# A perceiver block on one core: two head groups mixed in one go, and a new place and time for the context's load

## The chip, the cores and the metric

The kernel runs on one core of a Trainium2 chip. The metric is the device time of one execution, in microseconds, as the median of some executions. The core has five engines that run their own queues in order and wait for each other by semaphores: TensorE (PE in the profile, its weight loads PEld), VectorE (DVE), ScalarE (ACT), GpSimd (POOL) and SyncE (SP), which here only issues DMAs.

## The reference, cut to what matters

A perceiver block: cross attention of 128 queries per batch (2 batches, 512 features, 16 heads of 32) over 2048 context rows, then self attention, then a feed-forward product with inputs and weight quantised in blocks of 32. The softmax of the cross attention is taken over the axis of the queries (axis 2).

```python
x = x + cross(layernorm(x), ctx, Wq, bq, Wkv, bkv, Wo, bo)
#   q = x @ Wq + bq;  k, v = split(ctx @ Wkv + bkv);  s = q @ k.T / sqrt(32)
#   out = softmax(s, axis=2) @ v;  out @ Wo + bo
x = x + self_attention(layernorm(x), Wq, Wk, Wv, Wo, bo)
x = x + mx_quantised_linear(layernorm(x), weight, bias)
```

## The kernel before, in words

The context is worked through in 8 units of 512 rows (4 for each batch). A unit has 16 slots, so there are 128 slots, numbered g; below, "slot 5" is the slot g with g % 16 = 5 of some unit. A slot belongs to one group of four heads (m = 0 to 3, slots 4m to 4m + 3) and one tile of 128 context rows (t = 0 to 3). Four slots of one group are a quarter q (32 in all). In each slot the engines do:

- TensorE: `scores` (line 828, three matmuls of 256 columns: keys and queries are split in a high and a low part, in three planes), then a piece of the projection of the next keys or values where `PLAN` has one (every second slot), and behind the fourth slot of a quarter `mix(q - 1)`, the product of the exponentials with the values (line 835, 16 products with 32 columns of weights each, which are 32 matmuls in the trace).
- VectorE: the drain of a value piece, the maximum of the scores (line 1382), the low part of a key piece (`drain_K`, line 1179), the low part of a context chunk (`turned_low`, line 1170), the reciprocal of the sums, the turn of a context chunk (`turn`, line 1165), a step of the weight's quantisation (`QUANT_AT`), and steps of the self attention of batch 0.
- ScalarE: four exponentials (line 689), then the high part of a key piece (`split_K`, line 573) and of a context chunk (`split_turned`, line 565).
- GpSimd: the values scaled by the reciprocals (`scale`, line 493), once for each quarter.
- SyncE: its queue is written out by hand, slot by slot: the key copies (`move_keys`, line 381 for the six of the high part, line 386 for the two of the low part), the context's load (`reload_raw`, line 365, four DMAs), the queries' copies, and some weights.

`PLAN` puts the key pieces of unit u in slots 8 and 12 of unit u - 1 (groups 0 and 1) and in slots 0 and 4 of unit u itself (groups 2 and 3). It puts the value pieces of unit u + 1 in slots 2, 6, 10 and 14. A key piece is 12 matmuls of 512 columns (lines 756 to 758), a value piece 12 more (lines 766 to 768); the scores of a group need its key copies to have landed. The value piece of slot 2 waits for `turned_lo`, the low parts of all four chunks of its unit.

The context of unit u + 2 goes through `raw` (one buffer of 8 KB in each partition, loaded by 32-row blocks), is turned chunk by chunk into `ctx_turned` by VectorE in slots 6, 8, 10 and 12 of unit u, split by ScalarE in the same slots into `ctxT_hi`, and its low part is left in `ctxT_lo`, in the place of `ctx_turned`, two slots later. The load of the unit after that is issued in slot 12, behind the last turn. `ctx_turned`, `ctxT_hi` and `ctxT_lo` have two buffers, by units.

`k_lo`, the low part of a key piece on its way to the planes of `kS`, has one buffer: VectorE's `drain_K` waits for the copies of the piece before. `ex` has two buffers, by quarters: `exps` of quarter q waits for mix q - 2. The first memory of `ex` holds the key and value weights at the start.

Behind the slots is the tail: the self attention of batch 1 and the feed-forward product of both batches. There TensorE runs ten dummy products (`keep_clock`, line 774, 20 matmuls) between the product of batch 0 (`ffn(0)`) and the transposes of batch 1 (`quant_T(1)`, line 872), which wait for VectorE's quantisation of batch 1 (its last step at line 1141).

## Time and profile before

| what | us |
|---|---|
| median of 3 runs | 344.73 (343.72 to 346.34) |
| the profiled execution | 343.61 |
| its span, from the first to the last instruction | 341.9 |
| TensorE busy | 332.0 (97%) |
| VectorE busy | 254.6 (74%) |
| ScalarE busy | 249.1 (73%) |
| GpSimd busy | 49.2 (14%) |

The profiled execution is a little under the median of the runs. The span lies 1.7 us below its time: what lies around the first and the last instruction. The slots take the stretch from about 38 to 302 us, the tail the rest. A busy matmul is not TensorE at its peak, since matmuls overlap: their distance from start to start is what the queue costs.

### The profile page before, as it was taken

Reading aid. Unit: us, or ns where it says so; the run is one execution under the profiler, and the core shown is the slowest. Engines: PE = TensorE matmul, PEld = TensorE weight load, DVE = VectorE, ACT = ScalarE, POOL = GpSimd, SP = SyncE. Lnnn points to the kernel's source line nnn. Section 1 sums busy time; section 2 is a strip of 40 time slices with the busy share of each in tenths; the row PEclk is TensorE's granted clock in tenths of the full one; section 3 lists DMA queues with packets and bytes.
Section 4 is the critical chain, followed back from the end, with each engine's and each line's share of the span. In section 5 each row is a group of like instructions: output and inputs, shape, how many; then the busy total and the mean of one; then the engine's idle time right before and its main releaser. Section 6 shows DMA issues by size and latency. Waiting matters only on the chain.

```text
span 341.9 us, 7427 instructions
## 1 busy us (share of the span) xinstructions
PE 332.0 (97%) x2576; PEld 265.3 (78%) x2576; DVE 254.6 (74%) x453; ACT 249.1 (73%) x1163; POOL 49.2 (14%) x60
## 2 busy tenths in 40 slices
PE   6999999999999999999999999999999999899896
PEld 6888788888888888888886788688788888635555
DVE  2969859975987797787868997578655755648892
ACT  3456479985998699877995699787899898944300
POOL 8000032111112012100120121111111111200000
PEclk9999999999999999999999999999999999999999
DMA  7997931496359634994396459583643444840001
GB/s 257 291 281 201 199 66 35 113 200 141 93 125 209 152 88 119 204 235 116 80 222 201 127 168 198 134 280 79 196 114 94 99 102 115 272 157 1 2 0 61
DMA packets 43814, 49.78 MB, mean 146 GB/s; under 512 B 5112, under 2 KB 25344, under 8 KB 43648
## 3 DMA queue, kind: packets, MB, share of 16 engines
q1 hardware_dynamic: 43760, 49.30, 56.7%
q8 instruction: 20, 0.33, 0.4%
q14 instruction: 18, 0.15, 0.2%
q10 hardware_dynamic: 16, 0.00, 0.0%
HBM read 23.60 MB, written 0.52 MB: 71 GB/s over the span
## 4 chain that ended last, share of the span: by engine, by line
PE 89%; DVE 4%; ACT 3%; DMA 2%; issue 1%; POOL 0%; SPq 0%
PE score L828 14%; PE att L835 9%; PE proj L766 8%; PE proj L768 8%; PE proj L767 8%; PE proj L758 8%; PE proj L757 8%; PE proj L756 8%; ACT ex L689 2%; PE score L802 2%; DMA raw<-in_ctx 2%; PE att L774 1%; PE proj L991 1%; PE score L1012 1%; PE att L1012 1%
## 5 line engine op out<-in xcount | busy, mean ns | idle before, releaser
L689 ACT ACTIVATE ex<-score,negmax 128x128 f32<-128x128 f32 x512 | 181.1, 392 | 41.2 <-DVE negmax L1382 40.8
L689 ACT ACTIVATION_READ_ACCUMULATOR ex<-score,negmax 128x1 f32 x512 | 118.6, 232 | 0.0
L1382 DVE TENSOR_REDUCE negmax<-score 128x4 f32<-128x512 f32 x128 | 85.9, 679 | 27.1 <-PE score L828 26.9
L493 POOL TENSOR_TENSOR vn<-v,rsums 128x512 f32<-128x512 f32 x31 | 33.9, 1095 | 230.9 <-DVE rsums L1390 230.9
L766 PE MATMUL proj<-wkv_hi,ctxT_hi 128*128 128x512 f32 (+1 forms) x144 | 53.5, 371 | 0.0
L768 PE MATMUL proj<-wkv_hi,ctxT_lo 128*128 128x512 f32 (+1 forms) x144 | 53.2, 369 | 0.0
L767 PE MATMUL proj<-wkv_lo,ctxT_hi 128*128 128x512 f32 (+1 forms) x144 | 53.1, 369 | 0.0
L758 PE MATMUL proj<-ctxT_hi,wkv_lo 128*128 128x512 f32 x120 | 47.5, 396 | 0.0
L756 PE MATMUL proj<-ctxT_hi,wkv_hi 128*128 128x512 f32 x120 | 47.5, 396 | 0.0
L757 PE MATMUL proj<-ctxT_lo,wkv_hi 128*128 128x512 f32 x120 | 47.5, 396 | 0.0
L835 PE MATMUL att<-ex,vn 128*32 128x128 f32 x1024 | 34.8, 276 | 0.8 <-POOL vn L493 0.8
L828 PE MATMUL score<-q1S,kS 128*128 128x256 f32 x192 | 35.0, 302 | 0.3 <-ACT ex L689 0.3
L828 PEld LDWEIGHTS score<-q1S,kS 128*128 128x128 f32 x192 | 27.5, 188 | 8.6 <-issue 6.2
L828 PEld LDWEIGHTS score<-q0S,kS 128*128 128x128 f32 x192 | 28.1, 188 | 6.5 <-issue 2.6
L828 PE MATMUL score<-q0S,kS 128*128 128x256 f32 x192 | 31.8, 288 | 0.5 <-ACT ex L689 0.5
L1179 DVE SCALAR_TENSOR_TENSOR k_lo<-proj,bk_col,k_hi 128x512 fp32r<-128x512 f32 x28 | 20.9, 748 | 15.1 <-DMA kS<-k_lo 9.6
L835 PEld LDWEIGHTS att<-ex,vn 128*32 128x32 f32 x1024 | 25.9, 109 | 6.6 <-DVE vn L1423 1.5
L768 PEld LDWEIGHTS proj<-wkv_hi,ctxT_lo 128*128 128x128 f32 x144 | 27.0, 188 | 5.1
L766 PEld LDWEIGHTS proj<-wkv_hi,ctxT_hi 128*128 128x128 f32 x144 | 27.0, 188 | 4.2 <-DVE v L1192 0.4
L767 PEld LDWEIGHTS proj<-wkv_lo,ctxT_hi 128*128 128x128 f32 x144 | 27.0, 188 | 3.9
L1165 DVE STREAM_TRANSPOSE ctx_turned<-raw 128x512 f32<-128x512 f32 x28 | 29.6, 1065 | 0.0
L758 PEld LDWEIGHTS proj<-ctxT_hi,wkv_lo 128*128 128x128 f32 x120 | 22.6, 188 | 5.4
(251 smaller groups left out, 416.0 us busy)
## 6 DMA issues: line engine op xcount, KB each, us to landing
kS<-k_hi SPq DMA_DIRECT2D x120, 64.0 KB, 2.1
kS<-k_hi SPq DMA_DIRECT2D x60, 128.0 KB, 2.4
kS<-k_lo SPq DMA_DIRECT2D x58, 128.0 KB, 2.3
raw<-in_ctx SPq DMA_DIRECT2D x28, 256.0 KB, 5.1
raw<-in_ctx SPq DMA_DIRECT2D x1, 1024.0 KB, 5.3
v<-in_L_xattn_Wq SPq DMA_DIRECT2D x1, 1024.0 KB, 9.4
ex<-in_L_xattn_Wkv SPq DMA_DIRECT2D x1, 1024.0 KB, 10.0
fw<-in_L_ffn_weight SPq DMA_DIRECT2D x4, 256.0 KB, 7.1
```

Of the source, the lines that this page charges most:

```text
L493: nc.gpsimd.tensor_tensor(vn[:, q % 2].rearrange("p t (j d) -> p t j d", j=HG), v[:, u % 2, :, m * P:(m + 1) * P].rearrange("p t (j d) -> ...
L689: ins = nc.scalar.activation(ex[:, q % 2, t, j], score[t][:, j * TQ:(j + 1) * TQ], ACT.Exp, bias=negmax[:, t, j:j + 1], accum_out=sums[:, ...
L756: nc.tensor.matmul(bank[:], wkv_hi[:, c, w], ctxT_hi[:, par, c], start=c == 0, stop=False)
L757: nc.tensor.matmul(bank[:], wkv_hi[:, c, w], ctxT_lo[:, par, c], start=False, stop=False)
L758: ins = nc.tensor.matmul(bank[:], wkv_lo[:, c, w], ctxT_hi[:, par, c], start=False, stop=c == C - 1)
L766: nc.tensor.matmul(bank[:, cols], ctxT_hi[:, par, c, k], wkv_hi[:, c, w], start=c == 0, stop=False)
L767: nc.tensor.matmul(bank[:, cols], ctxT_hi[:, par, c, k], wkv_lo[:, c, w], start=False, stop=False)
L768: ins = nc.tensor.matmul(bank[:, cols], ctxT_lo[:, par, c, k], wkv_hi[:, c, w], start=False, stop=c == C - 1)
L828: ins = nc.tensor.matmul(score[t][:, plane * TQ:(plane + 2) * TQ], kS[:, m, plane, k], qS[b][:, m, plane], start=plane == 0, stop=True, sk ...
L835: ins = nc.tensor.matmul(att[b][D * j:D * j + D, m * TQ:(m + 1) * TQ], vn[:, q % 2, t, j * D:(j + 1) * D], ex[:, q % 2, t, j], start=False ...
L1165: nc.vector.transpose(ctx_turned[:, u % 2, c].rearrange("p (j d) -> p j d", d=D), chunk_raw[:, c]).then_inc(turned, 1)
L1382: nc.vector.tensor_reduce(negmax[:, t], score[t][:].rearrange("p (j q) -> p j q", j=HG), AX.X, ALU.max, negate=True).then_inc(maxed, 1)
```

## The change

- Up to quarter 28 two mixes run together behind the fourth slot of each even quarter (`mix(q - 2)`, `mix(q - 1)`), none behind the odd ones. `ex` gets a third buffer for it.
- `raw` gets two buffers, and lies in the place of `ctxT_hi` (its buffer n under buffer n of `ctxT_hi`). The context's load for unit u + 2 is issued in slot 5 of unit u, behind the key copies of slot 4, and waits for the last projection that reads `ctxT_hi` of unit u. Two turns stand in slot 11 and two in slot 12, two splits in slot 13 and two in slot 14 (each waits for all four turns), two low parts in slot 15 and two in slot 16, which is slot 0 of the next unit.
- `k_lo` gets two buffers, so `drain_K` waits for the copies of the piece before the last.
- `bias_rows` has two rows; the feed-forward's bias is loaded into the first of them behind the last drain, and TensorE and VectorE wait for it.
- The slots of the quantising steps change, one of the weight's four turns goes from slot 80 to 81, and six dummies stand in the tail instead of ten.

The diff, cut:

```diff
--- before.py
+++ after.py
@@ -36,6 +36,9 @@
 ROUND = 1.25 * 2.0 ** 20
 NEXT = 1.0 + 2.0 ** -23
 PLANES = 3
+
+EX = 3
+PAIRED = 28
...
@@ -73,8 +76,16 @@
 PLAN = plan_pieces()
 
 
-TURN = {slot_of(u, 0, 6 + 2 * c): (c, u + 2) for u in range(UNITS - 2) for c in range(C)}
-LOW_BEHIND = 2
+RELOAD, TURN = 5, {11: (0, 1), 12: (2, 3)}
+HIGH, LOW = {13: (0, 1), 14: (2, 3)}, {15: (0, 1), 16: (2, 3)}
+LAST_TURN = SLOTS * (UNITS - 2)
+
+
+def chunks_at(table, g):
+    return [(c, g2 // SLOTS + 2) for g2 in (g // SLOTS * SLOTS, g // SLOTS * SLOTS - SLOTS)
+            if 0 <= g2 < LAST_TURN for c in table.get(g - g2, ())]
+
+
 PROLOGUE = ([("T", c, 0) for c in range(C)] + [("K", m, 0) for m in range(C)]
             + [("V", t, 0) for t in range(3)])
 ORDER = PROLOGUE + [PLAN[g] for g in sorted(PLAN)]
@@ -86,10 +97,10 @@
 
 
 QUANT_STEPS = 11
-QUANT_IN = (0, 1, 2, 3, 4, 5, 7, 9, 15)
-QUANT_SLOTS = [g for g in range(3, 74) if g % SLOTS in QUANT_IN or g > 61][:QUANT_STEPS * C]
-
-WEIGHT_TURN = (78, 80, 82, 83)
+QUANT_IN = (2, 3, 4, 5, 6, 7, 8, 10, 14)
+QUANT_SLOTS = [g for g in range(3, 74) if g % SLOTS in QUANT_IN or g > 64][:QUANT_STEPS * C]
+
+WEIGHT_TURN = (78, 81, 82, 83)
...
-        raw = sb("raw", [P, UT, E])
+
+        with ExitStack() as until_turned:
+            raw = until_turned.enter_context(nc.sbuf_tensor("raw", [P, 2, UT, E], F32))
         ctxT_hi = sb("ctxT_hi", [P, 2, C, UK], F32R)
         with ExitStack() as until_split:
             ctx_turned = until_split.enter_context(nc.sbuf_tensor("ctx_turned", [P, 2, C, UK], F32))
...
-        k_lo = sb("k_lo", [P, UK], F32R)
+        k_lo = sb("k_lo", [P, 2, UK], F32R)
...
-        ex = sb("ex", [P, 2, UT, HG, TQ])
+        ex = sb("ex", [P, EX, UT, HG, TQ])
...
-        bias_rows = sb("bias_rows", [P, 3, E])
+        bias_rows = sb("bias_rows", [P, 2, E])
...
-        wo_sb = (over_q[:], raw[:])
+        wo_sb = (over_q[:], raw[:, 0])
...
-        blocks_raw = raw[:].rearrange("p t (q r) -> p (t q) r", r=P)
-        natural_raw = raw[:].rearrange("p t (m k) -> p t k m", k=C)
-        chunk_raw = raw[:].rearrange("p t (q a k) -> p k (t q) a", k=C, a=D)
+        blocks_raw = [raw[:, par].rearrange("p t (q r) -> p (t q) r", r=P) for par in range(2)]
+        natural_raw = raw[:, 1].rearrange("p t (m k) -> p t k m", k=C)
+        chunk_raw = [raw[:, par].rearrange("p t (q a k) -> p k (t q) a", k=C, a=D) for par in range(2)]
...
+            def last_use(u):
+                return max(NUM["K", C - 1, u], NUM["V", UT - 1, u]) + 1
+
             def reload_raw(u):
                 if u == 1:
                     sp.wait_ge(piece, NUM["T", C - 1, 0] + 1)
                 else:
-                    sp.wait_ge(turned, turned_at(C - 1, u - 1))
+                    sp.wait_ge(piece, last_use(u - 2))
                 for i in range(HG):
-                    sp.dma_start(blocks_raw[head_rows(i)], ctx_blocks[u % UNITS_PER_B, u // UNITS_PER_B, i]
+                    sp.dma_start(blocks_raw[u % 2][head_rows(i)], ctx_blocks[u % UNITS_PER_B, u // UNITS_PER_B, i]
                                  ).then_inc(ctx_loaded, 16)
...
-                        sp.dma_start(kS[first:first + 2 * D, m, plane].bitcast(F32), k_lo[rows].bitcast(F32)
+                        sp.dma_start(kS[first:first + 2 * D, m, plane].bitcast(F32), k_lo[rows, K_NUM["K", m, u] % 2].bitcast(F32)
...
-            sp.dma_start(raw[:], context(0)).then_inc(first_loaded, 16)
+            sp.dma_start(raw[:, 1], context(0)).then_inc(first_loaded, 16)
...
-            for n, row in enumerate((xbkv[E:2 * E], xbo, fb)):
+            for n, row in enumerate((xbkv[E:2 * E], xbo)):
...
             move_queries(0, q_hi_places[4:], q_hi[:, 0])
-            reload_raw(2)
             sp.wait_ge(cols_ready, 2)
             for i in range(HG):
                 sp.dma_start(weight_blocks[head_rows(i)], fW_blocks[i]).then_inc(fw_loaded, 16)
             for g in range(ALL_SLOTS):
+                if g % SLOTS == RELOAD:
+                    u = g // SLOTS
+                    if u + 2 < UNITS:
+                        reload_raw(u + 2)
+                    elif u + 2 == UNITS:
+                        sp.wait_ge(piece, last_use(u))
+                        sp.dma_start(wo_sb[1], weight(xWo)).then_inc(w_loaded["o", 1], 16)
                 if g in PLAN and PLAN[g][0] == "K":
                     move_keys(*PLAN[g][1:])
-                if g in TURN:
-                    c, u = TURN[g]
-                    if c == C - 1 and u + 1 < UNITS:
-                        reload_raw(u + 1)
-                    if c == C - 1 and u + 1 == UNITS:
-                        sp.wait_ge(turned, turned_at(c, u))
-                        sp.dma_start(wo_sb[1], weight(xWo)).then_inc(w_loaded["o", 1], 16)
...
+
+            sp.wait_ge(drained, len(ORDER))
+            sp.dma_start(bias_rows[:, 0], fb.partition_broadcast(P)).then_inc(fb_loaded, 16)
             sp.wait_ge(done["final"], 1)
...
             def split_turned(c, u):
-                act.wait_ge(turned, turned_at(c, u))
+                act.wait_ge(turned, turned_at(C - 1, u))
                 nc.scalar.activation(ctxT_hi[:, u % 2, c], ctx_turned[:, u % 2, c], ACT.Copy).then_inc(turned_hi, 1)
 
...
-                if t == 0 and q >= 2:
-                    act.wait_ge(mixed, B + q - 1)
+                if t == 0 and q >= EX:
+                    act.wait_ge(mixed, B + q - EX + 1)
                 for j in range(HG):
-                    ins = nc.scalar.activation(ex[:, q % 2, t, j], score[t][:, j * TQ:(j + 1) * TQ], ACT.Exp,
+                    ins = nc.scalar.activation(ex[:, q % EX, t, j], score[t][:, j * TQ:(j + 1) * TQ], ACT.Exp,
                                                bias=negmax[:, t, j:j + 1], accum_out=sums[:, q % 2, t, j:j + 1])
...
                     split_K(*PLAN[g][1:])
-                if g in TURN:
-                    split_turned(*TURN[g])
+                for c, u in chunks_at(HIGH, g):
+                    split_turned(c, u)
                 if g == NORM_T_OUT:
...
-                                           vn[:, q % 2, t, j * D:(j + 1) * D], ex[:, q % 2, t, j],
+                                           vn[:, q % 2, t, j * D:(j + 1) * D], ex[:, q % EX, t, j],
...
                 if b == 0:
-                    nc.tensor.matmul(bank[:, cols], ident[:], bias_rows[:, 2, cols], start=True, stop=False)
+                    pe.wait_ge(fb_loaded, 16)
+                    nc.tensor.matmul(bank[:, cols], ident[:], bias_rows[:, 0, cols], start=True, stop=False)
...
                 if t == UT - 1 and q:
-                    mix(q - 1)
+                    if q <= PAIRED and q % 2 == 0:
+                        mix(q - 2)
+                    if q > PAIRED or q % 2 == 0:
+                        mix(q - 1)
...
-            keep_clock(10, att[1], xt_filler)
+            keep_clock(6, att[1], xt_filler)
...
             def turn(c, u):
                 if c == 0:
                     dve.wait_ge(ctx_loaded, 16 * HG * u)
-                    if u >= 2:
-                        dve.wait_ge(piece, max(NUM["K", C - 1, u - 2], NUM["V", UT - 1, u - 2]) + 1)
-                nc.vector.transpose(ctx_turned[:, u % 2, c].rearrange("p (j d) -> p j d", d=D), chunk_raw[:, c]
+                nc.vector.transpose(ctx_turned[:, u % 2, c].rearrange("p (j d) -> p j d", d=D), chunk_raw[u % 2][:, c]
                                     ).then_inc(turned, 1)
...
                 n, bank = K_NUM["K", m, u], bank_of["K", m, u]
                 if u:
-                    _, m1, u1 = K_ORDER[n - 1 if n > C else 2]
-                    dve.wait_ge(k_moved[m1], k_moved_at(u1))
-                    ins = nc.vector.scalar_tensor_tensor(k_lo[:], bank[:], bk_col[:, m:m + 1],
+
+                    if n != C + 1:
+                        _, m1, u1 = K_ORDER[n - 2]
+                        dve.wait_ge(k_moved[m1], k_moved_at(u1))
+                    ins = nc.vector.scalar_tensor_tensor(k_lo[:, n % 2], bank[:], bk_col[:, m:m + 1],
                                                          k_stage(m, u).bitcast(F32), ALU.add, ALU.subtract)
                 else:
...
-                if g - LOW_BEHIND in TURN:
-                    turned_low(*TURN[g - LOW_BEHIND])
+                for c, u in chunks_at(LOW, g):
+                    turned_low(c, u)
                 if t == 0 and q:
                     dve.wait_ge(exped, UT * q)
                     nc.vector.reciprocal(rsums[:, (q - 1) % 2], sums[:, (q - 1) % 2]).then_inc(summed, 1)
-                if g in TURN:
-                    turn(*TURN[g])
+                for c, u in chunks_at(TURN, g):
+                    turn(c, u)
...
-            nc.vector.tensor_tensor(xt[:, 1], self_bank[1][:], bias_rows[:, 2], ALU.add).then_inc(done["rows_kept"], 1)
+            dve.wait_ge(fb_loaded, 16)
+            nc.vector.tensor_tensor(xt[:, 1], self_bank[1][:], bias_rows[:, 0], ALU.add).then_inc(done["rows_kept"], 1)
```

## Rows read from the trace of the kernel before

**Rows 1.** The page: granted clock in 40 slices (section 2), the chain by engine (section 4).

```profile
PEclk9999999999999999999999999999999999999999
...
PE 89%; DVE 4%; ACT 3%; DMA 2%; issue 1%; POOL 0%; SPq 0%
```

**Rows 2.** Waits over the whole span: who waited for whom, us, times, longest.

```profile
DVE k_lo L1179 <- DMA kS<-k_lo: 9.6, 5, 2.5
...
PE score L828 <- ACT ex L689: 0.9, 2, 0.5
```

**Rows 3.** The chain in order of time, slots 22 to 24: start us, us, what.

```profile
78.69 0.70 PE score L828 x6
...
82.19 0.35 PE score L828 x3
...
82.54 1.01 PE att L835 x32
...
83.55 0.56 PE score L828 x3
```

**Rows 4.** Timeline of TensorE's last mixes: start us, us, engine, line, operation.

```profile
298.40 1.08 PE L835 MATMUL att<-ex,vn 128*32 128x128 f32 x32 [0.79 <-POOL vn L493]
...
301.33 0.86 PE L835 MATMUL att<-ex,vn 128*32 128x128 f32 x24
```

**Rows 5.** Timeline of the tail around the dummies.

```profile
330.39 4.48 PE L774 MATMUL att<-wdT,ident 128*128 128x256 f32 x20
...
332.70 0.69 DVE L1141 SCALAR_TENSOR_TENSOR xn<-ex,small 128x512 f32<-128x512 f32 x1
...
334.49 0.41 PEld L872 LDWEIGHTS proj<-ident,xn 128*128 128x128 f32 x2
```

**Rows 6.** Timeline: the end of slot 20's keys, their split, the values of slot 34.

```profile
78.53 0.86 PE L828 MATMUL score<-q0S,kS 128*128 128x256 f32 x6
...
78.79 0.69 ACT L573 ACTIVATE k_hi<-proj,bk_col 128x512 fp32r<-128x512 f32 x1 [0.56 <-PE proj L758]
...
103.91 0.39 PE L766 MATMUL proj<-wkv_hi,ctxT_hi 128*128 128x512 f32 x1
```

**Rows 7.** Timeline of SyncE: six key copies, and four loads of the context.

```profile
170.31 2.90 SPq L365 DMA_DIRECT2D raw<-in_ctx  x4
...
216.77 3.73 SPq L381 DMA_DIRECT2D kS<-k_hi  x6
```

**Rows 8.** DMAs, single issues from 172.6 and 184.0: KB, us to landing; then all of `raw`.

```profile
raw<-in_ctx SPq DMA_DIRECT2D x1, 256.0 KB, 5.7
...
over_planes<-in_L_attn_Wq SPq DMA_DIRECT2D x1, 1024.0 KB, 6.2
...
DMA to landing us min/median/max: 3.4/5.2/7.8
```

**Rows 9.** VectorE and ScalarE at work: timeline, and at the end the chain.

```profile
26.83 4.08 DVE L1165 STREAM_TRANSPOSE ctx_turned<-raw 128x512 f32<-128x512 f32 x4
...
33.60 2.18 ACT L565 ACTIVATE ctxT_hi<-ctx_turned 128x512 fp32r<-128x512 f32 x4
...
128.25 0.25 DVE L1390 RECIPROCAL rsums<-sums 128x16 f32<-128x16 f32 x1 [0.38 <-ACT ex L689]
...
130.23 0.75 DVE L1179 SCALAR_TENSOR_TENSOR k_lo<-proj,bk_col,k_hi 128x512 fp32r<-128x512 f32 x1 [0.23 <-ACT k_hi L573]
...
130.89 0.68 DVE L1382 TENSOR_REDUCE negmax<-score 128x4 f32<-128x512 f32 x1
...
247.63 0.70 DVE negmax L1382
...
248.35 1.50 ACT ex L689 x8
```

**Rows 10.** The chain in unit 4: the output projection, and the local projections.

```profile
180.91 1.72 PE att L859 x4
...
206.28 1.78 PE att L885 x16
```

More of the change, by code:

```diff
@@ L209, in perceiver_block @@
         ex_f = ex[:].rearrange("p n t j q -> p (n t j q)")
-        wkv_raw = ex_f.rearrange("p (c n) -> p c n", c=C)
+        wkv_raw = ex_f[:, 0:2 * C * E].rearrange("p (c n) -> p c n", c=C)
         wq = v[:, 1]
@@ L279, in perceiver_block @@
         wkv_loaded = [sem(f"wkv_loaded{n}") for n in range(C)]
-        rows_loaded, abo_loaded, fw_loaded = (sem(n) for n in ("rows_loaded", "abo_loaded", "fw_loaded"))
+        rows_loaded, abo_loaded, fw_loaded, fb_loaded = (sem(n) for n in ("rows_loaded", "abo_loaded", "fw_loaded", "fb_loaded"))
         w_loaded = {(n, b): sem(f"w_{n}{b}_loaded") for n in ("o", "q", "k", "v") for b in range(B)}
@@ L351, in k_stage @@
             if u == 0:
-                return (k_hi[:, 0], k_hi[:, 1], k_lo[:], q1_lo[:].rearrange("p c q -> p (c q)"))[m]
+                return (k_hi[:, 0], k_hi[:, 1], k_lo[:, 0], q1_lo[:].rearrange("p c q -> p (c q)"))[m]
             return k_hi[:, K_NUM["K", m, u] % 2]
@@ L526, in _ @@
                     pool.wait_ge(xn_ready, B)
-                    pool.wait_ge(rows_loaded, 16 * 3)
+                    pool.wait_ge(rows_loaded, 16 * 2)
                     for b in range(B):
@@ L1223, in _ @@
                                         ALU.subtract).then_inc(q_low_placed, 1)
-            dve.wait_ge(rows_loaded, 16 * 3)
+            dve.wait_ge(rows_loaded, 16 * 2)
             for t in range(3):
```

## The prediction

> **What bounds the kernel now.** The page comes first, its chain of work that ended last: TensorE holds 89% of it, at full granted clock throughout [rows 1]. The waits say the same from the other side: in the whole span TensorE's score matmuls waited 0.9 us for ScalarE's exponentials, in two times [rows 2]. So in the 128 slots TensorE is simply full: a microsecond taken from its queue is a microsecond of the time, as long as nothing else becomes late. The same view has the wait that two `k_lo` buffers remove, VectorE for the copies of the low key part, 9.6 us in five times [rows 2]; TensorE did not wait behind it, so I give its removal 0 us.
>
> Next the chain in order of time, for what a mix costs inside the queue. Two slots of scores without a mix between them take 0.70 us. With a mix between them the same six matmuls and the mix take 0.35 + 1.01 + 0.56 = 1.92 us [rows 3]. One mix therefore costs 1.92 - 0.70 = 1.22 us. Its body alone is smaller: 32 matmuls last 1.08 us and 24 last 0.86 us [rows 4], so eight more cost 0.22 us and 32 cost 0.88 us. The remaining 0.34 us is what going from 128-column weights to 32-column weights and back costs.
>
> **The change part by part.** *Pairs.* Mixes 0 to 27 run as 14 blocks of two; 14 of the 28 goings to and fro disappear: 14 x 0.34 = 4.8 us. If a second mix right behind the first paid its entry again, this would be 0; rows 4 show a run of groups at one steady pace, so I take 4.8. The third `ex` buffer only keeps ScalarE from waiting for a later mix: `exps` of group q needs mix q-3, which stands ahead of that group's own scores in TensorE's queue. 0 us.
>
> *Dummies.* The ten dummies run from 330.39 for 4.48 us as 20 matmuls; VectorE's last step for batch 1 ends at 332.70 + 0.69 = 333.39, and the weights of the transposes behind the dummies load only at 334.49 [rows 5]. TensorE, not VectorE, is late there, by 1.1 us. Six dummies take 12 of 20 matmuls, so they end about 1.8 us earlier, before 333.39; VectorE is late next. Gain: 1.1 less a hand-over of some 0.1, so 1.0 us. It cannot be more; it is 0 or a loss only if the clock fell in the short idle time, and the granted clock is full in every slice of the tail [rows 1].
>
> *The new path of the context.* `raw` now has the place of `ctxT_hi`, so unit u+2's load cannot start before TensorE has used unit u's last keys (slot 4). Before, it was issued behind slot 12's turn for a first turn in slot 6 of the next unit, and nothing waited for it. I count from E, the end of slot 4's key matmuls, to the values of unit u+2 in slot 18 (slot 2 of the next unit), which need all four low parts.
>
> TensorE's own work in between, before: from 78.53 to 103.91, 25.38 us [rows 6]. It holds three single mixes (3 x 1.22); after, it holds one pair (2 x 0.88 + 0.34 = 2.10): 25.38 - 3.66 + 2.10 = 23.8 us.
>
> The context's path: ScalarE begins to copy the high keys at E + 0.26 and takes 0.69 us [rows 6], SyncE follows 0.07 later: E + 1.0. Its six high copies take 3.73 us to issue, 0.62 each [rows 7]; with the two low ones 5.0: the four loads start at E + 6.0. They take 2.90 us to issue, the last of them starts 2.3 after the first [rows 7], and it lands 5.7 us later [rows 8]: E + 14.0. That load of before also followed key copies, so I take it; the quickest and slowest landings of any load into `raw` were 3.4 and 7.8 [rows 8], so the bounds are E + 11.7 and E + 16.1. A piece takes 2.80 us, from 79.39 to 82.19 [rows 3]; TensorE reaches slot 11's scores after three pairs of scores and three pieces, 10.5 us, and VectorE has their maximum by about E + 12.0. So it stands some 2 us waiting for the load, with the rest of its queue, the maxima, behind it.
>
> From the landing VectorE works without a gap. Four turns are 4.0 us (4.08 for four) [rows 9]. Then, at 0.6 to 0.66 from start to start (a low key part at 130.23, the next maximum at 130.89) [rows 9]: the maxima of 12 to 16 (5 x 0.6), one low key part 0.66, one value drain 0.6, the quantising step of slot 14 0.5 (an estimate: as long as a maximum, or shorter), a reciprocal 0.2 (128.25 and its row), and four low parts, three at 0.6 and the last at 0.68. Together 4.0 + 3.0 + 0.66 + 0.6 + 0.5 + 0.2 + 2.5 = 11.5 us. ScalarE's branch runs beside it: after 4 turns, a maximum and a reciprocal (4.8), the maximum of 13 starts; the exponentials start 0.72 later and last 1.5 [rows 9], two splits are half of 2.18 [rows 9], then again 1.5 and 1.1, and VectorE's last low part 0.7: 4.8 + 0.72 + 1.5 + 1.1 + 1.5 + 1.1 + 0.7 = 11.4. Both give E + 25.5. TensorE wants the values at E + 23.8 (the added wait of ScalarE for all four turns costs nothing by itself, since slot 13's exponentials come after them anyway). **Stall: about 1.7, with hand-overs 1.8 us per unit.**
>
> Bounds: with the landing at E + 11.7 VectorE starts on its own time and the floor is what follows slot 14's values: drain 0.6, maximum 0.6, two low parts 1.2, maximum 0.6, two low parts 1.28 and a hand-over 0.25 make 4.5 against TensorE's 0.70 + 2.80 + 0.70 = 4.2, so 0.3. With E + 16.1 it is 3.9.
>
> Which units pay: unit 0's load is free after slot 2, with no keys to copy ahead of it, so only the floor, 0.3. Units 1, 2 and 3 pay 1.8 each, 5.4. In unit 4 TensorE also has the output projection, 2 x 1.72, and the local projections, 1.78 [rows 10], so it needs the values 5.2 us later; but the 1 MB load of slot 68 (landed after 6.2 us [rows 8]) now stands right ahead of the context's on SyncE, and the normalisation stands between the turns. The landing is then between E + 14.7 and E + 20.9; I take E + 17, which gives E + 29.5 against 29.0 and some 0.7 us with hand-overs (0 to 4). In unit 5 TensorE has more of batch 0's self attention on its side than in unit 4, and no weight is loaded ahead of the context: 0. Sum of the stalls: 0.3 + 5.4 + 0.7 = 6.4 us.
>
> *The rest.* The quantising steps move to slots where VectorE idles; the weight's turn moves from slot 80 to 81, since 80 now has two low parts; the last bias row is loaded behind the last drain, in the slots, and used at the end of the tail, so the two waits for it find it there; without that cover they would cost a load's 3.4 to 7.8 us. SyncE's new wait in slot 5, for a piece already drained, is over when it comes; behind its four loads stand slot 8's key copies, which start up to 1 us later and are wanted eight slots on. 0 each.
>
> Sum, against the profiled execution's 343.6 us: -4.8 - 1.0 + 6.4 = +0.6, so 344.2. That execution lies 1.1 below the median of the runs, 344.73; on the median's scale the sum gives 345.3. I say 345.0, **no change that can be told**: a measurement of this kernel tells about 1% (3.4 us) from nothing.
>
> **The rivals.** *The load is in time.* If the landing is 2 us quicker, only the floor stays, in four units 1.2 us: 343.6 - 5.8 + 1.2 = 339.0, 340.1 on the median's scale, faster by over 1%. For it: the median landing of 5.1 to 5.2 is shorter than mine [rows 8]; against it: the load now follows eight copies and is followed by eight more. 0.24.
>
> The Trainium skill, "DMA: Bandwidth & Descriptors", section "Anatomy of one DMA — SWDGE (gpsimd) path", prices a transfer at 2.0 us plus its bytes at 436 GB/s, fitted on the other kind of queue. An estimate by that page for the last 256 KB is 2.6 us, which would land the context at E + 10.9 and leave the floor alone, the time of the rival above; the row of 5.7 us disagrees. 0.06 for it.
>
> *The load is later still (the other side).* Place: the landing of the context in units 1 to 3, which the copies on both sides of it stretch. From 0.9 us per unit on (3 x 0.9 = 2.7, on top of 0.6) the time is over 1% above that of before; at 1.6 it is 344.2 + 4.8 = 349.0. For it: the slowest landing of 7.8 [rows 8]; against it: loads of before already lay between copies. 0.18.
>
> *Pairs save nothing*, because a mix pays its entry each time: 343.6 - 1.0 + 6.4 = 349.0. Against it: the steady pace in rows 4. 0.07.
>
> **How the numbers follow.** My forecast has 0.45, and its own range is 342 to 348. Faster is the load in time and the page's rule, 0.24 + 0.06 = 0.30; slower is the late load and the vain pairs, 0.18 + 0.07 = 0.25; the forecast is the 0.45 between. The range goes from 340.0, where only the floor stalls, to 349.5, where the load is late by half of its upper bound.
>
> **What would show it.** In the profile after: blocks of 64 mixing matmuls, 14 of them, with plain six-score runs of 0.70 us where a mix was; a wait of TensorE for VectorE's low parts, 1 to 3 us each, ahead of the values of slots 34, 50 and 66; VectorE's turns of slot 11 waiting for the DMA into `raw`; in the tail the transposes right behind VectorE at no wait for dummies. The forecast is wrong if the first turn does not wait for the load, if TensorE's values do not wait for the low parts, or if the mixing blocks keep 1.22 us for each mix.

## The result, and the profile after

The changed kernel takes 350.34 us (median, 349.65 to 350.68), the kernel before 345.29 in the same comparison: ratio 1.0155, with the interval 1.0127 to 1.0182. It is slower by 1.5%, and lies above the forecast's range of 340.0 to 349.5. The profiled execution took 349.65 us with a span of 347.9, 6.0 more than the span before.

The page of the changed kernel: granted clock, the chain by engine, one group of instructions, the context's loads.

```profile
PEclk9999999999999999999899999999999999999999
...
PE 60%; DVE 16%; DMA 10%; SPq 5%; ACT 5%; issue 3%; POOL 0%; ACTq 0%
...
L1185 DVE STREAM_TRANSPOSE ctx_turned<-raw 128x512 f32<-128x512 f32 x28 | 28.7, 1067 | 11.1 <-DMA raw<-in_ctx 11.1
...
raw<-in_ctx SPq DMA_DIRECT2D x28, 256.0 KB, 5.9
```

Before, TensorE held 89% of the chain [rows 1]. Now it holds 60%; VectorE, the DMAs, SyncE's queue and ScalarE have most of the rest, and VectorE's turns stood 11.1 us waiting for the loads into `raw`. The waits of TensorE (who waited for whom: us, times, longest):

```profile
PE proj L784 <- DVE ctxT_lo L1190: 2.9, 3, 1.6
PE proj L774 <- DVE k_lo L1201: 1.9, 2, 1.1
...
PE score L846 <- ACT ex L707: 1.4, 3, 0.5
PE att L903 <- ACT outT L629: 1.1, 1, 1.1
PE att L943 <- ACT xn L665: 0.9, 1, 0.9
...
PE att L890 <- DVE xn L1138: 0.7, 1, 0.7
```

Before, only the 0.9 for the exponentials was there [rows 2]. The values (line 784) wait for the low context parts, as forecast, but in units 0 to 2 alone (0.3, 1.0 and 1.6 us). In unit 3 TensorE stands 1.1 us for a low key part in slot 64, and comes to the values of slot 66 at 174.98, when the low parts have just ended (174.78). The other rows are new too, and none of them was in the forecast: keys that wait for a low key part, and three steps of batch 0's self attention that wait for VectorE or ScalarE.

The chain in order of time shows where it begins. First unit 1 (E, the end of slot 4's keys, is at 78.60), then unit 3 (E at 147.27), then unit 4 (E at 183.38): start us, us, what.

```profile
86.72 5.57 DMA raw<-in_ctx
...
92.32 2.10 DVE ctx_turned L1185 x2
...
102.23 1.24 DVE ctxT_lo L1190 x2
...
103.61 0.47 PE proj L784
...
155.50 8.15 DMA raw<-in_ctx
...
171.21 0.43 PE proj L774
...
174.98 0.42 PE proj L784
...
189.48 0.55 SPq L458
...
192.13 9.43 DMA raw<-in_ctx
```

The last of the four loads needs 5.57 us in unit 1, 8.15 in unit 3 and 9.43 in unit 4. Ahead of unit 4's stands the 1 MB weight of slot 68 (line 458), which the forecast knew. Ahead of unit 3's stands another 1 MB, the output projection's weight of slot 50, which it did not count. SyncE's timeline shows it (queue, line, operation, number of issues):

```profile
147.26 0.44 SPq L455 DMA_DIRECT2D over_q<-in_L_xattn_Wo  x1
148.29 3.87 SPq L397 DMA_DIRECT2D kS<-k_hi  x6
152.21 1.23 SPq L402 DMA_DIRECT2D kS<-k_lo  x2
153.48 2.65 SPq L381 DMA_DIRECT2D raw<-in_ctx  x4
```

From such rows comes this table. A unit's stall is its time from E to the next E, less what the kernel before needed (32.91 us in units 0 to 3, 40.03 in unit 4, 37.12 in unit 5), plus the 0.72 that its two pairs save (2 x 0.36, below).

| unit | load landed | values began | E to next E | stall | forecast |
|---|---|---|---|---|---|
| 0 | in time | E + 24.2 | 32.71 | 0.5 | 0.3 |
| 1 | E + 13.7 | E + 25.0 | 33.45 | 1.3 | 1.8 |
| 2 | E + 15.2 | E + 26.8 | 35.21 | 3.0 | 1.8 |
| 3 | E + 16.4 | E + 27.7 | 36.11 | 3.9 | 1.8 |
| 4 | E + 18.2 | E + 31.7 | 41.66 | 2.4 | 0.7 |
| 5 | in time | E + 30.1 | 37.64 | 1.2 | 0 |

In unit 6 a wait of before is gone (-0.4). The stalls come to 11.9 us where the forecast had 6.4. With 14 pairs at -0.36 (-5.0), the dummies (-1.1) and slots that began 0.3 later, that gives +6.1; the spans differ by 6.0. The stalls are what is left of E to next E when the pairs' saving is taken out, so this says that nothing else grew, and not what each stall waited for.

The tail, from the timeline: the dummies, VectorE's last step, and the transposes behind both.

```profile
337.57 2.75 PE L792 MATMUL att<-wdT,ident 128*128 128x256 f32 x12
...
339.88 0.69 DVE L1163 SCALAR_TENSOR_TENSOR xn<-ex,small 128x512 f32<-128x512 f32 x1
...
340.62 0.51 PE L890 MATMUL proj<-ident,xn 128*128 128x128 f32 x2 [0.30 <-DVE xn L1163]
```

The dummies now end at 340.32, ahead of VectorE's step at 340.57, and the transposes follow that at once. Before, they followed the dummies [rows 5].

### The profile page after: what moved, and what is told of

Same layout as the page of the kernel before. It is cut to its first block, busy times and chain, and to the rows that moved or that the text cites. A ratio compares the mean times of both kernels' runs of the same rounds, so it can differ in the third digit from the quotient of the medians.

```text
span 347.9 us, 7404 instructions
## 1 busy us (share of the span) xinstructions
PE 329.9 (95%) x2568; PEld 265.6 (76%) x2568; DVE 254.5 (73%) x453; ACT 249.0 (72%) x1163; POOL 50.2 (14%) x60
## 4 chain that ended last, share of the span: by engine, by line
PE 60%; DVE 16%; DMA 10%; SPq 5%; ACT 5%; issue 3%; POOL 0%; ACTq 0%
DMA raw<-in_ctx 10%; PE score L846 8%; PE att L853 6%; PE proj L784 6%; PE proj L786 5%; PE proj L785 5%; PE proj L774 5%; PE proj L775 5%; PE proj L776 5%; DVE ctx_turned L1185 4%; DVE negmax L1404 3%; ACT ex L707 3%; DVE ctxT_lo L1190 2%; SPq L381 2%; SPq L397 2%
## 5 line engine op out<-in xcount | busy, mean ns | idle before, releaser
L511 POOL TENSOR_TENSOR vn<-v,rsums 128x512 f32<-128x512 f32 x31 | 34.6, 1115 | 233.5 <-DVE rsums L1412 233.5
L774 PE MATMUL proj<-ctxT_hi,wkv_hi 128*128 128x512 f32 x120 | 48.3, 403 | 1.9 <-DVE k_lo L1201 1.9
L1185 DVE STREAM_TRANSPOSE ctx_turned<-raw 128x512 f32<-128x512 f32 x28 | 28.7, 1067 | 11.1 <-DMA raw<-in_ctx 11.1
L846 PE MATMUL score<-q1S,kS 128*128 128x256 f32 x192 | 33.7, 299 | 0.9 <-ACT ex L707 0.9
L853 PE MATMUL att<-ex,vn 128*32 128x128 f32 x1024 | 31.9, 274 | 0.8 <-POOL vn L511 0.8
L846 PEld LDWEIGHTS score<-q0S,kS 128*128 128x128 f32 x192 | 27.7, 188 | 5.2 <-issue 1.2
L846 PE MATMUL score<-q0S,kS 128*128 128x256 f32 x192 | 30.1, 285 | 0.5 <-ACT ex L707 0.5
L853 PEld LDWEIGHTS att<-ex,vn 128*32 128x32 f32 x1024 | 26.8, 110 | 4.7 <-DVE vn L1445 1.5
L774 PEld LDWEIGHTS proj<-ctxT_hi,wkv_hi 128*128 128x128 f32 x120 | 22.9, 191 | 6.6 <-DVE k_lo L1201 2.3
```

The lines of the kernel that those rows point to most:

```text
L511: nc.gpsimd.tensor_tensor(vn[:, q % 2].rearrange("p t (j d) -> p t j d", j=HG), v[:, u % 2, :, m * P:(m + 1) * P].rearrange("p t (j d) -> ...
L774: nc.tensor.matmul(bank[:], wkv_hi[:, c, w], ctxT_hi[:, par, c], start=c == 0, stop=False)
L846: ins = nc.tensor.matmul(score[t][:, plane * TQ:(plane + 2) * TQ], kS[:, m, plane, k], qS[b][:, m, plane], start=plane == 0, stop=True, sk ...
L853: ins = nc.tensor.matmul(att[b][D * j:D * j + D, m * TQ:(m + 1) * TQ], vn[:, q % 2, t, j * D:(j + 1) * D], ex[:, q % EX, t, j], start=Fals ...
L1185: nc.vector.transpose(ctx_turned[:, u % 2, c].rearrange("p (j d) -> p j d", d=D), chunk_raw[u % 2][:, c]).then_inc(turned, 1)
```

## The experiments

The question was where 6 us of TensorE's saved work went. My theory: into the landing of the context in units 2 to 4, behind other transfers in SyncE's queue. The rivals: the pairs save nothing once the load is moved, or waits other than the landing (key copies, ScalarE's order) make the difference. The kernel before, timed beside the eleven kernels, had 344.5 us (e1 to e4), 344.8 (e5 to e8) and 344.3 (e9 to e11).

**e1, the load first.** The context's load ahead of slot 4's key copies:

```
+                if g % SLOTS == RELOAD - 1 and g // SLOTS + 2 < UNITS:
+                    reload_raw(g // SLOTS + 2)
                 if g % SLOTS == RELOAD:
...
-                    if u + 2 < UNITS:
-                        reload_raw(u + 2)
-                    elif u + 2 == UNITS:
+                    if u + 2 == UNITS:
```

> The context's load stands one place earlier on SyncE, ahead of slot 4's key copies instead of behind them; all else is the change's kernel. Path theory (the chain from slot 4's keys over the copies, the load, the turns, splits and low parts to slot 18's values sets units 1 to 4): the last load lands some 8 us behind the keys instead of 13.7 to 18.2, VectorE's first turn no longer waits, TensorE's waits ahead of the values of slots 34, 50, 66 and 82 shrink to under 0.7 us each, and the time falls by 7 to 9 us to about 342. Rival (VectorE's and ScalarE's own row of work in slots 11 to 16 is what is late, and the load only fills time that is there): the waits ahead of the values stay above 1 us and the time falls by under 2 us. Second rival (the key copies now come late instead): TensorE waits for them at the scores of slot 12, some 2 us a unit.

345.86 us (344.27 to 347.73), ratio 1.003 (1.001 to 1.005). In units 1 and 2 the load landed at E + 7.8 and E + 8.1 and only the smallest stall stayed (E to next E 32.7). Unit 3 spoiled it. TensorE's waits in e1:

```profile
PE score L846 <- DMA kS<-k_lo: 3.4, 1, 3.4
```

SyncE's timeline there:

```profile
144.79 3.67 SPq L381 DMA_DIRECT2D raw<-in_ctx  x3
148.56 5.46 SPq L397 DMA_DIRECT2D kS<-k_hi  x6
```

And the chain:

```profile
154.70 5.41 DMA kS<-k_lo
```

Behind the 1 MB of slot 50 the four loads, and behind these the key copies: the last of the copies landed after 5.4 us (2.3 is the median of the changed kernel), and TensorE waited 3.4 us for them. That is the second rival of the expectation, in one unit. The load can't simply go first while the big load stands there.

**e2, the weights late.** The two 1 MB loads leave their places ahead of the context's load:

```
-QUERIES_MOVE, OUT_WEIGHT_LOAD = range(9, 9 + 3 * Q_COPIES, 3), 50
+QUERIES_MOVE, OUT_WEIGHT_LOAD = range(9, 9 + 3 * Q_COPIES, 3), 54
...
-                if g == ROWS_OUT:
+                if g == ROWS_OUT + 2:
```

> Two 1 MB weight loads are issued behind the context's load instead of ahead of it: the output weight from slot 50 to slot 54, the local query weight from slot 68 to slot 70. Path theory with the weights as the cause of the late landings in units 3 and 4: the last landing in these units goes from 10.2 and 12.0 us behind the first issue to about 8, the values of slots 66 and 82 start 2 us earlier each, units 1 and 2 stay as they are, the time falls by about 4.5 us to 346. Rival (the landings are late because of the key copies on both sides, as the prediction's second rival had it): units 3 and 4 keep their landings within 0.7 us, the time falls by under 1 us.

347.39 us (345.5 to 350.5), ratio 1.008 (1.0053 to 1.0108), 3 us less than the change. Unit 3's load landed at E + 13.6 instead of 16.4, unit 4's at 15.1 instead of 18.2, units 1 and 2 as they were: the big loads are worth 2.8 and 3 us of landing. The Trainium skill, "DMA: Bandwidth & Descriptors", section "Queues, rings and completion order", says that on each DMA engine the descriptors of one issuing engine's row are consumed in ring order; the 8.15 and 9.43 us behind a 1 MB load, and their going with it, agree.

The time fell by 3.0 us and not by the 4.5 expected. Part of it is a new wait in unit 3. The 1 MB of slot 54 now stands ahead of the key copies of slot 56, and the last of these landed at 169.39. Slot 64's scores, which need it, began at 169.48, after 1.77 us in which TensorE stood idle. The low parts ended at 172.37 and the values began at 173.40, so some 0.9 us of unit 3's stall (2.0) is this wait, not the load.

**e3, single mixes.** The change without its pairs:

```
-PAIRED = 28
+PAIRED = -1
```

> Every mix is issued behind its own quarter again, as before the change; the third buffer and the context's new path stay. If pairs save 0.34 us each wherever they stand, the time rises by 4.8 us to 355. Path theory: in units 1 to 4 the stretch from slot 4's keys to slot 18's values is set by the load and not by TensorE, so the mixes that single issue puts back into it are free, while the stretch behind it holds one mix instead of two (1.22 us instead of 2.10): each of these units becomes some 0.9 us shorter, the others about 0.3 to 0.7 longer, and the time falls by about 2 us to 348.

350.06 us (349.43 to 350.79), ratio 1.0146 (1.0122 to 1.017): the same as with pairs, 350.34. The pairs don't save their 4.8 us here. With pairs units 1, 2, 4 and 5 take 0.5 us longer each than with single mixes (unit 1: 33.45 against 32.91, where TensorE came late enough not to wait), units 0, 3 and 6 are 0.2, 0.6 and 1.5 shorter. Where another path sets the start of the values, a pair only puts a mix behind them that stood ahead. My own theory's number missed too, by 2 us; the loads landed at E + 15.6, 17.8 and 18.5 in units 2 to 4 of this kernel, later than in the changed one.

**e4, e1 and e2 together.** Both edits above.

> The load ahead of the key copies and both weight loads behind it. Path theory: only the floor of 0.3 to 0.5 us of TensorE's wait a unit is left, the time is 341 to 342, under the kernel before by about 1%. Rival as for the first of these runs: 348.

341.19 us (340.88 to 341.47), ratio 0.9887 (0.9867 to 0.9907): faster than both kernels. Loads land at E + 7.4 to E + 8.9 in units 1 to 4. The page's chain by engine:

```profile
PE 78%; DVE 13%; ACT 4%; issue 2%; DMA 2%; POOL 0%; SPq 0%; DVEq 0%
```

Two of TensorE's waits that are left in the slots of e4:

```profile
PE att L943 <- ACT xn L665: 0.9, 1, 0.9
...
PE proj L784 <- DVE ctxT_lo L1190: 0.8, 3, 0.3
```

**e5, e4 with single mixes.** `PAIRED = -1` in the kernel of e4 (`-PAIRED = 28`, `+PAIRED = -1`).

> The kernel of run e4 (context's load ahead of slot 4's key copies, both weight loads late) with every mix on its own again. If a pair saves 14 x 0.34 = 4.8 us wherever TensorE is the bound, and run e3 showed nothing only because the context's path set the units, this is 341.2 + 4.8, less the 0.27 us of waits for the low parts in units 1 to 3 (TensorE is later there by a mix), so about 345.0. If pairs are worth nothing in themselves, 341.2.

343.24 us (343.03 to 343.36), ratio 0.9941 (0.9918 to 0.9964): 2.1 us above e4, between the two expectations. A pair in the chain of e4, slots 43 and 44 (start us, us, what):

```profile
121.71 0.35 PE score L846 x3
122.06 1.88 PE att L853 x64
123.95 0.55 PE score L846 x3
```

The single mix at the same place in the chain of e5:

```profile
123.54 0.35 PE score L846 x3
123.89 1.01 PE att L853 x32
124.90 0.56 PE score L846 x3
```

A pair costs 0.35 + 1.88 + 0.55 - 0.70 = 2.08 us, two single mixes 2 x 1.22 = 2.44: 0.36 saved, in each of the 14. Of these 5.0 us 3.0 are given back in e4: 1.5 in units 0 to 2 to the low parts, 0.6 in unit 3, where TensorE waits for the key copies of slot 56, 0.4 in unit 4 and 1.2 in unit 5, mainly to ScalarE's order (with another order, in e8, these units are 0.2 and 0.9 shorter); 0.8 comes back in unit 6, where only e5 waits for ScalarE.

**e6, ten dummies.** `keep_clock(10, ...)` in the kernel of e4.

> The kernel of run e4 with ten dummies in the tail instead of six. If the four dummies stood on the path by 1.0 us, as the prediction priced them, 342.2, and the transposes behind them load their weights with VectorE long done. If VectorE's last step sets the end with either number, 341.2.

343.16 us (342.46 to 344.77), ratio 0.9945 (0.9925 to 0.9965), 2.0 above e4. From the last slot's scores to the end it is 44.90 us against 43.75: the dummies' part is 1.1. The rest lies in the slots, and is not the dummies': TensorE stood 1.03 us idle before slot 64's scores began at 165.14 (0.29 in e4). The profile names no releaser, but the last key copy of slot 56, which these scores need, landed at 165.05, 0.09 us ahead; in e4 it landed at 164.07 and the scores began at 164.16. It is the wait of e2, for copies behind the 1 MB of slot 54; why they landed 1 us later than in e4 is open. The timeline, VectorE's last step and the weight load of the transposes:

```profile
332.22 0.69 DVE L1163 SCALAR_TENSOR_TENSOR xn<-ex,small 128x512 f32<-128x512 f32 x1
...
334.02 0.41 PEld L890 LDWEIGHTS proj<-ident,xn 128*128 128x128 f32 x2
```

The transposes' weights load 1.1 us after VectorE's end, as in [rows 5].

**e7, one k_lo.** The second buffer taken out of e4 (`k_lo[:, 0]` for every piece), with the wait of before.

> The kernel of run e4 with one buffer for the low key part, so that VectorE waits for the two copies of the piece before. Prediction's price of the second buffer, 0: 341.2 us, with waits of VectorE of 1 to 3 us ahead of the low parts that nobody waits for. Rival: VectorE's waits come ahead of the turns and push the low context parts of slots 15 and 16 back, some 0.5 us in each of four units, so 343.

347.75 us (346.45 to 348.69), ratio 1.0069 (1.0044 to 1.0094): 6.6 us above e4, more than either theory expected. Waits of VectorE and TensorE in e7:

```profile
DVE k_lo L1200 <- DMA kS<-k_lo: 16.2, 9, 3.7
...
PE proj L784 <- DVE ctxT_lo L1190: 4.5, 4, 1.5
```

The chain of e7 in unit 1 (E at 78.60):

```profile
85.96 3.98 DMA kS<-k_lo
...
92.92 2.00 DVE ctx_turned L1185 x2
```

With the load in time, the wait for the key copies is what stands ahead of the turns: they begin at E + 14.3 instead of 11.9. Of the 7.6 us between the profiled executions of e7 and e4, 5.9 lie in units 1 to 4. Another 1.5 lie in units 6 and 7: there VectorE waits 1.8 us for low key copies (to 294.25), its last value drain ends at 298.23, and TensorE's output projection, which needs that drain, begins at 298.33.

**e8, splits last.** The kernel of e4 with ScalarE's copies for batch 0 ahead of the splits in slots 78 and 93, and the low parts spread:

```
-                for c, u in chunks_at(HIGH, g):
-                    split_turned(c, u)
                 if g == NORM_T_OUT:
                     norm_T_out(0)
...
+                for c, u in chunks_at(HIGH, g):
+                    split_turned(c, u)
...
-HIGH, LOW = {13: (0, 1), 14: (2, 3)}, {15: (0, 1), 16: (2, 3)}
+HIGH, LOW = {13: (0, 1), 14: (2, 3)}, {14: (0,), 15: (1, 2), 16: (3,)}
...
-QUANT_IN = (2, 3, 4, 5, 6, 7, 8, 10, 14)
+QUANT_IN = (2, 3, 4, 5, 6, 7, 8, 9, 10)
```

> The kernel of run e4 with two orders changed: in ScalarE's slots 78 and 93 the copies of batch 0's tail stand ahead of the splits of the context, and VectorE's low parts stand one in slot 14, two in slot 15, one in slot 16, with the quantising step of slot 14 moved to slot 9. If what is left of TensorE's waits in run e4 is only these queue orders, the waits of 0.93 and 0.25 us for ScalarE and three of 0.27 us for the low parts go: 341.2 - 1.2 - 0.8 = 339.2. If the reordered work makes others wait (the maximum of slot 15, the exponentials behind the copies), 341 or more.

341.51 us (340.63 to 342.71), ratio 0.9888 (0.9857 to 0.9919): no gain over e4. The waits named are gone, but for one of 0.5 for the low parts in unit 0, and units 2 and 3 take 32.37 and 32.59 us instead of 32.71 and 32.75; but in unit 6 another stands up (TensorE's waits):

```profile
PE att L966 <- ACT fw L677: 0.7, 1, 0.7
```

From the first to the last slot's scores it is 257.2 against 258.05 us, 0.8 of the 2.0 expected. The six times fall in two groups, 340.6 to 340.9 and 342.1 to 342.7. The profiled execution is of the later one: it began its slots 1.9 us later than e4's, which the edit doesn't touch; that is not explained.

**e9, queries later.** In the changed kernel, `range(10, 10 + 3 * Q_COPIES, 3)` for the query copies, since one of them (0.67 us) stood ahead of unit 2's load.

> The changed kernel with the copies of batch 1's queries one slot later (slots 10, 13, ... 43 instead of 9, 12, ... 42), so that none stands between slot 36's key copies and the context's load of slot 37. If the landing at E + 15.2 in unit 2 (13.7 in unit 1) is that copy ahead of the load, the load starts at E + 6.1 there, lands near 13.8, and TensorE's stall falls by about 1.5 us in unit 2 alone: 348.8. If only the copy's own 0.7 us of issuing counts, 349.6. If a landing follows something else (chance, the copies behind), 350.3.

350.14 us (350.01 to 351.72), ratio 1.0177 (1.0147 to 1.0208): no gain. Unit 2's load still started at E + 6.7 and landed at E + 15.3. SyncE's timeline ahead of E = 112.64 says why (the first row holds the last three of slot 32's six high copies):

```profile
108.56 3.64 SPq L397 DMA_DIRECT2D kS<-k_hi  x3
...
113.52 0.67 SPq L407 DMA_DIRECT2D q1S<-q_lo  x1
114.29 3.75 SPq L397 DMA_DIRECT2D kS<-k_hi  x6
```

The key copies of slot 36 now began at E + 1.65 instead of 1.02. Those of slot 32 had begun as early as in the changed kernel and in e11 (5.95 to 5.96 us ahead of E in all three), but the fifth of them took 2.36 us to issue (1.65 and 1.63 in the other two, 0.59 in e4), and the query copy of slot 34 came behind it. The last load also took 6.54 us to land. So this run doesn't tell what the query copies cost. e2 and e11 differ in them alone: unit 2's load landed at E + 15.4 in e2 and at 14.1 in e11.

**e10, one k_lo in the change.** The edit of e7 in the changed kernel.

> The changed kernel with one buffer for the low key part, as before the change. The prediction priced the second buffer at 0. If VectorE stands waiting for the context in units 1 to 4 anyway, its wait for the copies of slot 4 lies inside that: 350.3, and run e7's 6 us come only where the load is in time. If the wait for the copies adds to the wait for the load, up to 2 us in each of four units, 355 or more.

352.25 us (350.33 to 353.82), ratio 1.0221 (1.0183 to 1.0259). Units 1 to 5 took the same time as in the changed kernel (0.1 us more in sum); the 1.8 us of its profile lie behind them, in units 6 and 7, where 0.3 is a wait of TensorE for a low key part, and 0.9, for which the profile names no releaser, one for VectorE's last value drain: it ends at 301.03, late as in e7, and the output projection, which needs it, begins at 301.13. VectorE's waits:

```profile
DVE ctx_turned L1185 <- DMA raw<-in_ctx: 8.5, 4, 2.7
DVE k_lo L1200 <- DMA kS<-k_lo: 7.7, 5, 3.3
```

The wait for the load was 11.1 us in the changed kernel: VectorE's new wait lies partly inside it, and units 1 to 5 don't see it. So a price of 0 holds there, and not in the last two units.

**e11, queues clear.** e2 and e9 together: the load behind slot 4's key copies, nothing else ahead of it.

> Run e2 (both 1 MB weight loads out of the way) and the query copies of run e9 together, the rest as in the changed kernel: the context's load still behind slot 4's key copies, but in units 1 to 4 with nothing else ahead of it. This is the queue that the prediction assumed for units 1 to 3. If its failed step is the landing of units 2 to 4 and the rest of its sum holds, the landings come at E + 13.6 to 14.0 in units 1 to 3, the low parts 11.3 later, and the time is 345 to 346. If waits beyond the landing made the difference, it stays near run e2's 347.4.

345.45 us (344.45 to 348.66), ratio 1.0039 (1.0001 to 1.0078). The loads landed at E + 14.0, 14.1, 13.8 and 15.0 in units 1 to 4; stalls of 0.5, 1.6, 1.9, 1.4, 0.6 and 1.2 in units 0 to 5, and -0.4, make 6.8. The profile is of the quickest execution, 344.45. In unit 3 TensorE also waited 1.2 us for the key copies of slot 56, behind the 1 MB of slot 54, but the low parts ended at 171.25 and the values began at 171.50, so that wait explains at most 0.1 us of the stall. Unit 2's chain (E at 112.21):

```profile
120.33 5.94 DMA raw<-in_ctx
...
126.29 2.09 DVE ctx_turned L1185 x2
...
136.47 1.21 DVE ctxT_lo L1190 x2
...
137.81 0.47 PE proj L784
```

## Why the prediction was wrong

The step that failed is "Units 1, 2 and 3 pay 1.8 each", with one landing of E + 14.0 for all three, and beside it the landing of unit 4, "I take E + 17". The landing was E + 13.7 in unit 1 alone. In unit 3 it was 16.4, because the forecast did not see the 1 MB of slot 50 in the queue, though it priced the same thing in unit 4; there, 18.2. In unit 2 it was 15.2, 1.5 more than in unit 1: the load started 0.7 later, behind a query copy, and its last part took 6.4 us instead of 5.6, for which no run gives a sure cause. In four kernels with this queue (the changed one, e2, e3, e10) it was 14.6 to 15.6; in e11, without the query copy, 14.1. With these things out of the way (e11) the landings are 13.8 to 14.1 in units 1 to 3 and the stalls there 1.6, 1.9 and 1.4 against the forecast's 1.8. The stalls in all are 6.8 against 6.4, the profiled execution lies 0.8 above that of before where the sum had 0.6, and the median of 345.45 stands beside the sum's 345.3. So the size of the landing was wrong, and with the right one the sum comes out near. That it comes so near is in part luck: units 1 to 3 paid 0.5 less than forecast in e11, and unit 5's 1.2 and unit 6's -0.4 were not in the sum at all.

From the landing on the working held in units 1 and 2: 11.5 us of serial work were forecast between the landing and the values; it was 11.3 and 11.6. In unit 3 it was 11.3 again, but there TensorE itself, late behind the low key part, arrived as the low parts ended. TensorE's own 23.8 us up to the values (24.2 in unit 0, with a wait of 0.3 in it) and the start of the load (E + 6.1 in unit 1) held too.

"In unit 5 ... 0" and unit 4's 0.7 failed a second way. The forecast had TensorE wait at the values in unit 4, and there it waited for nothing. It waited at steps of batch 0 whose copies on VectorE and ScalarE stand behind the moved turns and splits: 0.7 and 1.1 us in unit 4, 0.9 in unit 5. Nor was TensorE there at E + 29.0, as forecast: with these waits gone (e8) the values of unit 4 began at E + 29.7. And 17 plus 11.5 is 28.5; the forecast's E + 29.5 has a further 1.0 us that no row was given for. In e4 the wait for VectorE is gone and 0.25 and 0.9 are left; e8, which puts ScalarE's copies first, removes both, and another of 0.7 then shows in unit 6.

The pairs, -4.8 forecast, were -5.0 of TensorE's work, and the dummies, -1.0, were -1.1. The Trainium skill, "TensorEngine Tiling (Array Packing)", section "Key Properties", says that a change of tiling mode drains TensorE; the 0.36 us for one change to 32-column weights and back is in line with it. The floor of 0.3 was 0.5. The price of 0 for the second `k_lo` buffer holds in units 1 to 5 of the change (e10), under cover of the late load; without that cover, in e4, the buffer is worth 6.6 us (e7).

Of the rivals, the later load came nearest (349.0 on the scale of the profiled execution, which had 349.65). It named the right place, and key copies as the cause; shown as causes are the 1 MB loads in units 3 and 4 (e2) and, by one profile each, the query copies in unit 2 (e11 beside e2). "Pairs save nothing" gave the same 349.0 and looked right in e3, but e5 refutes its mechanism. The load in time (339 to 340) is what e4 became, at 341.2. The quick price of a transfer that the forecast quoted from the Trainium skill, "DMA: Bandwidth & Descriptors", section "Anatomy of one DMA — SWDGE (gpsimd) path" (an estimate of 2.6 us), disagrees: the last loads took 5.57, 6.38, 8.15 and 9.43.

## What to carry to other kernels

When a transfer moves from slack onto the critical path, walk its queue for every iteration that it runs in, and list all that stands ahead of it there: what differs between iterations (a big weight, a copy) sets the landing, not the median. A saving on one engine is worth only what the next-latest path leaves: test the part again after the new bound is gone, since here the pairs went from 0 to 2 us and a buffer from some 0 to 2 us to 6.6. Take big loads out of the way before the urgent one is put first; one without the other gave 345.9 and 347.4 us, both 341.2. And look at what the moved load then stands ahead of: here it was the key copies of slot 56, for which TensorE waited up to 1.8 us.

## What the runs showed of the hardware that was not expected

TensorE's clock fell inside the slots. The changed kernel by windows (bounds, length, busy time and number of instructions by engine, granted clock, DMA share, GB/s):

```profile
163.00:167.00 4.00, 4.00 (x23) 3.35 (x22) 3.33 (x5) 0.65 (x4) 0.44 (x1) 1.00 0.53 116
167.00:170.00 3.00, 1.33 (x8) 0.92 (x7) 3.00 (x5) 2.44 (x13) 0.61 (x1) 0.97 0.08 20
170.00:173.00 3.00, 3.00 (x8) 2.33 (x8) 3.00 (x7) 3.00 (x15) 0.00 (x0) 0.50 0.53 140
174.00:177.00 3.00, 3.00 (x17) 2.47 (x16) 1.58 (x4) 3.00 (x17) 1.05 (x1) 1.00 0.23 54
```

TensorE was busy 1.33 of 3.00 us, waiting for late work, and then ran at 0.50 (1.2 GHz) for three; the matmuls of the keys took 0.43 us each instead of 0.23. It cost next to nothing here, as the low parts that the values behind them need ended at 174.78, 0.2 us before the values began.

A wait costs more than the idle time shown: behind the 0.27 us for the low parts in e4 the first matmul of the values took 0.47 us instead of 0.23, and the unit lost 0.5.

With a 1 MB load and four more in flight SyncE also issued more slowly: the six key copies took 5.46 us to issue in unit 3 of e1, 2.28 of them for one copy, against 3.76 for six in unit 1 of the changed kernel.

Single issues stretched elsewhere too. In the changed kernel SyncE's median issue takes 0.59 us; behind 25 us 14 of 292 took more than 0.85. Two of them came behind the 1 MB and the context's load of units 3 and 4 (2.03 us at 156.22, 1.50 at 193.42). The other 12 each overlapped one of the 20 packets of 16 KB that the page lists as `q8 instruction`, and so did e9's copy of 2.36 us. Other issues overlapped such a packet and were not slow, and that the packets are the cause is not shown.
